# Graph 1's row scores, column scores, sums and first values placed inside graph 0's feed-forward part

## The edit

In the second turn alone, three pairs of row scores of graph 1 are made in place from q and k (a contraction over 32 rows in three terms, instead of over 96 rows of the stacked copies) right behind the first up product of graph 0. The fourth pair stays on the stacked copies and comes behind the fourth up product. The turning of the maxima moves between the second and third down products. Three of the four pairs of column scores, and the sums and first values of the first four heads (`both(0)`), move from behind to ahead of the transposes of x2. The first three exponentials move on ScalarE behind the fourth gelu. The filler ahead of the transposes goes from 16 to 6 products. Other banks are used, part of a weight split on VectorE and GpSimd is moved, and so are a stacking order and one DMA.

```diff
 # TensorE
+            def rows_ahead(pairs):
+                for k in range(NG):
+                    for t in range(NT):
+                        for n, (i, j) in enumerate(((0, 0), (0, 1), (1, 0))):
+                            for p in pairs:
+                                rows = slice(p * DH, (p + 1) * DH)
+                                last = mm(pair[B_AHEAD_AR[p]][:, k, t], qk[rows, 0, i, k, t * P:(t + 1) * P], qk[rows, 1, j, k, :],
+                                          start=n == 0, stop=n == 2, skip_group_check=True)
+                                if k == NG - 1 and t == NT - 1 and n == 2:
+                                    last.then_inc(sa_mm.sem, 1)
...
+            def up_and_down_ahead(graph, nxt):
+                up(0, B_FIRST_UP[0]).then_inc(up_mm.sem, 1)
+                pe.wait_ge(v_done.sem, v_done.at(nxt))
+                pe.wait_ge(qk_split.sem, qk_split.at(nxt))
+                rows_ahead((0, 1, 2))
+                up(1, B_FIRST_UP[1]).then_inc(up_mm.sem, 1)
+                pe.wait_ge(mx_a_done.sem, mx_a_done.at(nxt, 1))
+                up(2, B_FIRST_UP[2]).then_inc(up_mm.sem, 1)
+                up(3, B_FIRST_UP[3]).then_inc(up_mm.sem, 1)
+                pe.wait_ge(mx_a_done.sem, mx_a_done.at(nxt, 2))
+                pe.wait_ge(stacked_a[3].sem, stacked_a[3].at(nxt))
+                score_rows(3, B_AHEAD_AR[3]).then_inc(sa_mm.sem, 1)
+                pe.wait_ge(*split_of(W2A))
+                pe.wait_ge(act_split.sem, act_split.at(graph, 1))
+                pe.wait_ge(act_done.sem, act_done.at(graph, 2))
+                down(0)
+                pe.wait_ge(act_split.sem, act_split.at(graph, 2))
+                down(1)
+                pe.wait_ge(mx_a_done.sem, mx_a_done.at(nxt))
+                maxima_turned(B_AMT).then_inc(amt_mm.sem, 1)
+                pe.wait_ge(*split_of(W2B))
+                pe.wait_ge(act_split.sem, act_split.at(graph, 3))
+                down(2)
+                pe.wait_ge(act_split.sem, act_split.at(graph))
+                down(3)
+                pe.wait_ge(ashifted.sem, ashifted.at(nxt))
+                pe.wait_ge(stacked_a[0].sem, stacked_a[0].at(nxt))
+                pe.wait_ge(stacked_a[1].sem, stacked_a[1].at(nxt))
+                score_cols(0, B_AC[0]).then_inc(sta_mm.sem, 1)
+                pe.wait_ge(stacked_a[2].sem, stacked_a[2].at(nxt))
+                score_cols(1, B_AC[1]).then_inc(sta_mm.sem, 1)
+                pe.wait_ge(probs_a.sem, probs_a.at(nxt, 1))
+                score_cols(2, B_AC[2]).then_inc(sta_mm.sem, 1)
+                pe.wait_ge(probs_a.sem, probs_a.at(nxt, 3))
+                both(0)
...
                 if g2 is not None:
                     if opened(g2):
-                        idle(B_X, 16)
+                        idle(B_X2T, 6)
                     pe.wait_ge(ln_done[LN_M].sem, ln_done[LN_M].at(g2))
                     transposed(B_X2T, x2).then_inc(x2t_mm.sem, 1)
...
 # ScalarE
-                    gelu(3, B_UP[3]).then_inc(act_done.sem, 1)
-                    if opened(g2):
+                    gelu(3, up_banks[3]).then_inc(act_done.sem, 1)
+                    if opened(g2):
+                        for p in range(3):
+                            act_e.wait_ge(sta_mm.sem, sta_mm.at(g3, p + 1))
+                            exp_cols(p, B_AC[p]).then_inc(probs_a.sem, 1)
                         weights(LV)
...
 # VectorE
                     project(g3)
-                    weights(W2A, W2B)
+                    weights(W2A)
...
                     nc.vector.tensor_copy(act_hi[:, 0], act[:, 0]).then_inc(act_hi_done.sem, 1)
+                if opened(g2):
+                    dve.wait_ge(sa_mm.sem, sa_mm.at(g3, 1))
+                    maximum(0, B_AHEAD_AR[0]).then_inc(mx_a_done.sem, 1)
+                    dve.wait_ge(sa_mm.sem, sa_mm.at(g3, 2))
+                    maximum(1, B_AHEAD_AR[1]).then_inc(mx_a_done.sem, 1)
...
+                if opened(g2):
+                    dve.wait_ge(sa_mm.sem, sa_mm.at(g3, 3))
+                    maximum(2, B_AHEAD_AR[2]).then_inc(mx_a_done.sem, 1)
...
                 if opened(g2):
+                    weights(W2B)
+                    dve.wait_ge(sa_mm.sem, sa_mm.at(g3))
+                    maximum(3, B_AHEAD_AR[3]).then_inc(mx_a_done.sem, 1)
+                    dve.wait_ge(down_part.sem, down_part.at(g2, 1))
+                    dve.wait_ge(act_done.sem, act_done.at(g2))
+                    nc.vector.tensor_copy(act_hi[:, 0], act[:, 0]).then_inc(act_hi_done.sem, 1)
+                    dve.wait_ge(amt_mm.sem, amt_mm.at(g3))
+                    shift(H, bank(B_AMT)[0:H, 0, :]).then_inc(ashift.sem, 1)
                     weights(WF)
 # SyncE
-                        for h in ((0, 1, 2, 3) if opened(g2) else (2, 0, 1, 3)):
+                        for h in ((3, 0, 1, 2) if opened(g2) else (2, 0, 1, 3)):
                             stack(h, stack_a, stacked_a)
...
+                    if opened(g2):
+                        sp.wait_ge(ashift.sem, ashift.at(g3))
+                        sp.dma_start(stack_a[STK:TALL, 0, :, :].bitcast(F32), shift_a[0:H, :].bitcast(F32)).then_inc(ashifted.sem, 16)
 # GpSimd: the low part of LV goes behind the first two masks of the next turn
-                        weights(LQ, LK, LV)
+                        weights(LQ, LK)
...
+                if opened(g2):
+                    weights(LV)
```

More of the change, by code:

```diff
@@ L93, in opened, with ahead @@
     return graph == 0
+def ahead(graph):
+    return graph == 1
 def closing(graph):
@@ L222, in build @@
         last_rows = [leaky_s[:, p] for p in range(SLOTS)] + [act[:, 0:2]]
-        B_V, B_UP = (3, 0), (5, 4, 1, 3)
+        B_V, B_UP, B_FIRST_UP = (3, 0), (5, 4, 1, 3), (5, 4, 6, 7)
+        B_AHEAD_AR = (3, 0, 1, 0)
         B_RR, B_TN, B_AR, B_AC = (3, 0, 1, 3), (0, 0, 1, 0), (1, 3, 0, 3), (1, 0, 1, 3)
@@ L369, in body @@
                 if g2 is not None:
-                    if not opened(g2):
+                    if not opened(g2) and not ahead(g2):
                         sp.wait_ge(ashift.sem, ashift.at(g2))
@@ L536, in body @@
                         masked(1, nc.gpsimd).then_inc(probs1_done[0].sem, 1)
+                        if ahead(g2):
+                            pool.wait_ge(*split_of(LV))
                         pool.wait_ge(probs_a.sem, probs_a.at(g2, 3))
@@ L719, in body @@
             def body(g0, g1, g2, g3):
-                if g2 is not None:
+                if g2 is not None and not ahead(g2):
                     act_e.wait_ge(sta_mm.sem, sta_mm.at(g2, 1))
@@ L788, in body @@
                     copy(probs[:, :, 1], pair[B_TN[1]][:]).then_inc(probs_r.sem, 1)
+                up_banks = B_FIRST_UP if opened(g2) else B_UP
                 if g2 is not None:
@@ L792, in body @@
                     act_e.wait_ge(up_mm.sem, up_mm.at(g2, 1))
-                    gelu(0, B_UP[0]).then_inc(act_done.sem, 1)
+                    gelu(0, up_banks[0]).then_inc(act_done.sem, 1)
                 if g1 is not None:
@@ L798, in body @@
                     act_e.wait_ge(up_mm.sem, up_mm.at(g2, 2))
-                    gelu(1, B_UP[1]).then_inc(act_done.sem, 1)
+                    gelu(1, up_banks[1]).then_inc(act_done.sem, 1)
                     if opened(g2):
@@ L802, in body @@
                     act_e.wait_ge(up_mm.sem, up_mm.at(g2, 3))
-                    gelu(2, B_UP[2]).then_inc(act_done.sem, 1)
+                    gelu(2, up_banks[2]).then_inc(act_done.sem, 1)
                     if opened(g2):
@@ L1240, in body @@
                     nc.vector.tensor_copy(ident_b, ident[:]).then_inc(ident_low, 1)
-                if g3 is not None:
+                if g3 is not None and not opened(g2):
                     dve.wait_ge(sa_mm.sem, sa_mm.at(g3, 1))
                     maximum(0, row_banks(g3)[0]).then_inc(mx_a_done.sem, 1)
-                if g2 is not None:
+                if g2 is not None and not opened(g2):
                     dve.wait_ge(down_part.sem, down_part.at(g2, 1))
@@ L1708, in body @@
                     pe.wait_ge(x1t_split.sem, x1t_split.at(g2))
+                    if opened(g2):
+                        up_and_down_ahead(g2, g3)
+                if g2 is not None and not opened(g2):
                     up(0, B_UP[0]).then_inc(up_mm.sem, 1)
@@ L1721, in body @@
                     up(3, B_UP[3]).then_inc(up_mm.sem, 1)
-                    if opened(g2):
-                        pe.wait_ge(*split_of(W2A))
                     pe.wait_ge(act_split.sem, act_split.at(g2, 1))
@@ L1726, in body @@
                     down(0)
-                if g3 is not None and not opened(g3):
+                if g3 is not None and not opened(g3) and not opened(g2):
                     if ran(g3, 1):
@@ L1735, in body @@
                     rows(g3, 1)
-                if g2 is not None:
+                if g2 is not None and not opened(g2):
                     pe.wait_ge(act_split.sem, act_split.at(g2, 2))
                     down(1)
```

(18 more changed lines are left out.)

## The program it belongs to

```python
# layer 0: attention with masked values, then a feed-forward part
scores = q @ k.T / sqrt(32)                  # 8 heads of 32
attn = softmax(scores)
out = sum(((attn * (adj == r)) @ v[r]) for r in range(4))
x = ln(src + out @ Wo + bo, g1, beta1)
x = ln(x + gelu(x @ W1 + b1) @ W2 + b2, g2, beta2)        # x2 in the kernel
# layer 1
e = leaky_relu((x @ Lq) @ (x @ Lk).T)
h = softmax(where(adj > 0, e, -9e15)) @ (x @ Lv)
out = ln(concat([ln(h), x]) @ Wffn.T) + x
```

## The kernel as it stood

| | |
|---|---|
| three runs, us | 428.24, 429.12, 428.01 |
| the profiled execution's own time, us | 427.21 |
| its span on the slowest core, us | 425.3 (423.6 to 425.3 over the cores) |
| TensorE busy | 398.9 us, 94% |
| VectorE busy | 363.7 us, 86% |
| ScalarE busy | 264.0 us, 62% |
| GpSimd busy | 208.6 us, 49% |
| chain that ended last | TensorE 57%, VectorE 28%, ScalarE 4%, GpSimd 4%, issue 2%, DMA 2% |

### Profiler output for the unedited kernel

How to read it: one execution, slowest core, us unless ns; L and a number is a source line. 1 busy time by engine, 2 the same in 40 slices (tenths; PEclk the granted TensorE clock), 3 DMA queues, 4 the chain that set the end, 5 groups by cost and what they waited for, 6 DMA issues and landing times.

```text
span 425.3 us, 9699 instructions; the slowest of 8 cores (423.6 to 425.3 us)
## 1 busy us (share of the span) xinstructions
PE 398.9 (94%) x3748; PEld 346.8 (82%) x3748; DVE 363.7 (86%) x902; ACT 264.0 (62%) x553; POOL 208.6 (49%) x234
## 2 busy tenths in 40 slices
PE   8798989999999999999999899999999999999882
PEld 7668977899788986898888887898788977897771
DVE  5798984888899978998899879998899979886893
ACT  3354525796559763895479663995478654882830
POOL 3423478235763658255844558354934566261030
PEclk9999999999999999999999999999999999999997
DMA  7791823362162515172244406081335316000001
GB/s 182 172 253 61 209 68 86 90 145 79 26 151 57 156 39 135 41 172 77 67 110 99 131 22 165 12 198 52 94 84 131 93 27 149 2 25 2 2 25 33
DMA packets 29271, 39.58 MB, mean 93 GB/s; under 512 B 3816, under 2 KB 17952, under 8 KB 29088
## 3 DMA queue, kind: packets, MB, share of 16 engines
q1 hardware_dynamic: 29216, 38.88, 35.8%
HBM read 14.69 MB, written 2.10 MB: 39 GB/s over the span
## 4 chain that ended last, share of the span: by engine, by line
PE 57%; DVE 28%; ACT 4%; POOL 4%; issue 2%; DMA 2%; SPq 1%; POOLq 0%; DVEq 0%; ACTq 0%
PE pair L1308 29%; PE pair L1335 11%; DVE leaky_s L974 4%; PE pair L1359 4%; PE pair L1323 3%; PE pair L1474 3%; DVE stats L906 3%; PE pair L1428 3%; DVE mx_a L984 2%; DVE qk L990 2%; DVE pair L965 2%; PE pair L1349 2%; POOL rstd L480 2%; DVE x L921 2%; SPq L345 1%
## 5 line engine op out<-in xcount | busy, mean ns | idle before, releaser
L644 ACT ACTIVATE leaky_s<-leaky_s,low_r 128x256 f32<-128x256 f32 x124 | 61.4, 498 | 12.7 <-DVE low_r L974 11.8
L484 POOL TENSOR_TENSOR act_r_lo<-act,act_r_hi 128x512 fp32r<-128x512 f32 x32 | 44.9, 1405 | 45.2 <-DVE act_r_hi L1219 32.5
L478 POOL TENSOR_TENSOR rstd<-mv,eps 128x2 f32<-128x2 f32 x32 | 7.3, 228 | 93.8 <-DVE mv L910 93.8
L637 ACT ACTIVATE leaky_s<-pair 128x1024 f32<-128x1024 f32 x28 | 28.8, 1029 | 37.6 <-PE pair L1349 33.7
L331 POOL TENSOR_TENSOR probs<-probs,rel 128x512 f32<-128x512 f32 x28 | 33.1, 1202 | 16.5 <-DVE rel L1117 14.6
L632 ACT ACTIVATE probs<-pair 128x1024 f32<-128x1024 f32 (+1 forms) x30 | 30.2, 1010 | 16.9 <-PE pair L1359 16.5
L974 DVE CUSTOM_DVE_ANT_0 leaky_s<-pair,off_q 128x256 f32<-128x256 f32 x112 | 40.5, 417 | 0.0
L984 DVE TENSOR_REDUCE mx_a<-pair 128x4 f32<-128x1024 f32 x32 | 38.2, 1219 | 1.9 <-PE pair L1428 1.4
L965 DVE TENSOR_TENSOR pair<-pair,leaky_s 128x1024 f32<-128x1024 f32 x28 | 34.4, 1228 | 4.4 <-ACT leaky_s L637 4.3
L1359 PE MATMUL pair<-ident,leaky_s 128*128 128x128 f32 x248 | 32.3, 274 | 1.8 <-ACT v_a L632 1.5
L684 ACT ACTIVATE probs<-pair 128x1024 f32<-128x1024 f32 x32 | 31.8, 1024 | 2.7 <-PE pair L1464 2.6
(11 more groups left out here) (248 smaller groups left out, 1190.0 us busy)
## 6 DMA issues: line engine op xcount, KB each, us to landing
stack_a<-qk SPq DMA_DIRECT2D x84, 128.0 KB, 2.3
stack_r<-qk SPq DMA_DIRECT2D x84, 128.0 KB, 2.4
xt<-in_xT SPq DMA_DIRECT2D x8, 256.0 KB, 3.6
adj_a<-in_adjT SPq DMA_DIRECT2D x8, 256.0 KB, 3.4
xn<-in_x SPq DMA_DIRECT2D x8, 256.0 KB, 3.0
adj_q<-in_adj SPq DMA_DIRECT2D x8, 256.0 KB, 3.6
out<-n SPq DMA_DIRECT2D x7, 256.0 KB, 2.2
leaky_s<-in_w SPq DMA_DIRECT2D x3, 512.0 KB, 10.0
```

Of the source, the lines that this page charges most:

```text
L484: return nc.gpsimd.tensor_tensor(dst, src, hi, ALU.subtract)
L644: last = nc.scalar.activation(rows[:, k, t], rows[:, k, t], ACT.Exp, scale=-1.0, bias=low_r[:, p, k, t:t + 1], accum_out=den_r[:, t, k * G ...
```

## Expected

TensorE's order was taken to set the end: with column scores, exponentials, sums and filler ahead of the x2 transposes, lv moves from 71.36 to 73.6 us, 2.2 later; about 2.0 carried to the end gives 430.2 us, range 428.4 to 431.6.

## Timing with the edit

Slower: a run takes 0.7% more time than it did.

The changed kernel took 431.25 us (median of five runs, 431.10 to 432.70). The ratio to the kernel before is 1.007, 95% interval 1.0042 to 1.0098: slower by about 3.0 us, worked out as 0.007 times 428.24. Every ratio is taken against the kernel before on the same chip, from executions in the chip's faster state alone; there the kernel before had a median of 429.75 us on the chip of the second comparison and of 429.56 us on a third.

A forecast was written before the change was run, and what follows sets the result against it.

The forecast's parts named there:

- Ahead of the transposes stands a serial chain of exponentials and sums: Ahead of graph 0's x2 transposes: column scores from 56.7, exponentials until 61.7, sums to 63.5, filler to 64.9; transposes had started at 61.22.
- The table load, 1.28 us, is exposed on it: After the first column scores, ScalarE loads its table, 1.28 us, before three exponentials of 1.03 us, delaying the chain.
- TensorE mostly waiting: During ScalarE's table load, 1.28 us, and three exponentials of 1.03 us each, TensorE mostly waits, until 61.7 us.
- The filler saved is more than eaten: Ahead of the x2 transposes: 2.3 us of filler saved, outweighed by exposed table load and exponentials; lv 2.2 us later.
- From the transposes to lv: Transposes to lq 2.16 us, then lq 1.66, lk 1.42, column scores 0.6, exposed exponential 1.03, sums 1.8; lv at 73.6.
- Behind lv nothing absorbs it: After lv, nothing idles long enough to absorb the 2.2 us delay, so about 2.0 us is carried to the end.

The follow-up runs named there:

- second comparison: The changed kernel run again as it is, against the kernel before on the chip of three of the follow-up runs: 431.57 us, ratio 1.0043 (1.0030 to 1.0056).

## Looking back

### Why the prediction was right in its direction and wrong in its size and its reasons

The measured change is +3.0 us (ratio 1.007, 1.0042 to 1.0098), +1.8 us in a second comparison (1.0043, 1.0030 to 1.0056); the forecast was +2.0 us. As a ratio, 1.0047, that lies inside both intervals, but 1.0 us under the first figure, and it came as near as it did by luck: one term of its sum measured nothing, and another, which it lacked, made up for it.

**Main cause.** TensorE now waits twice with nothing to do, 0.64 and 1.11 us, for exponentials of graph 1 that the change puts ahead of graph 0's x2 transposes, and behind these waits its granted clock fell from 1.00 to 0.50 on four of eight cores. The first sums and values took 3.41 us on one of these, in place of 1.93 on a core that kept its clock. Graph 0's lv projection, which comes behind graph 1's last sums and is here the mark of how late the turn is, came 2.2 to 2.7 us late on those cores, counted from graph 0's first up product, and 0.76 us late on three of the others. The metric is the slowest core, and in each of the five runs that was one with a low mean clock, 0.986 to 0.989 (the mean also holds dips elsewhere). The 0.76 us are the second part of the cost: a serial stretch of exponentials, sums and, on the chain, six filler products of 1.54 us, which starts the transposes 1.9 us later or more on every core. Moving the same six fillers from behind the sums into the two waits, with nothing else changed, kept the clock at 1.00 there on all eight cores and gave a ratio of 0.998 (0.9960 to 0.9995). So the order of the products is not what costs; the empty waits and the filler behind them are. Either remedy alone was not enough: with the waits filled and the filler left, 1.0034; without the filler and with the waits empty, 1.0071 (on another chip, against the kernel before there).

**"Ahead of the transposes stands a serial chain of exponentials and sums": right.** The chain of waits after runs through just these: 2.89 us of exponentials, 1.93 us of sums, 1.54 us of filler.

**"The table load, 1.28 us, is exposed on it": wrong, a term of the sum that measured nothing.** On core 4 it ran at 53.62 us, right behind the last gelu, while TensorE did down products; the first exponential came at 59.40 us. In the kernel before it also ran right behind ScalarE's instruction before it, the high part of x2, which ended at 62.51 us; that this came behind the transposes made the load look like a part of the exponentials. The Trainium skill ("ScalarE: Activation LUTs", What ACT_TABLE_LOAD costs) puts a load at about 1283 ns. The trace agrees, 1.28 us; only its place was misjudged. With the column scores 0.4 us earlier than the forecast 56.7, at 56.3 us, this is why lv came 0.76 us late on a core at full clock and not 2.2.

**"TensorE mostly waiting" was priced as waiting only: the step that failed.** The forecast put the clock at nothing. The same waits brought it down, which cost 1.5 to 1.9 us at lv on four cores, and so lv was 2.2 to 2.7 us late on those: near the forecast 2.2, but by luck, as two errors offset each other. That waiting does this was shown apart: the kernel before, with 6 fillers in place of 16 and nothing moved, let TensorE wait 2.73 us, lost clock on all eight cores and took 1.0033 of the time (1.0018 to 1.0049). The Trainium skill ("TensorE: Matmul & The Clock Gate", What's actually happening) has the clock at half rate by default and lets activity release it. The traces agree with the half rate and the full one: ahead of the waits the clock was 1.00 of 2.4 GHz, behind them 0.50.

**"The filler saved is more than eaten": right, but the filler that was left belonged to the cost.** The forecast counted the six remaining fillers at 1.4 us as given. They took 1.54 us on the chain, and on core 5 x2 was ready at 60.39 us, before the sums ended at 61.80 and the fillers began.

**From the transposes to lv: right in length, not in path.** The forecast had 8.7 us from the start of the transposes to lv, and a full-clock core took 8.9, with the fourth exponential exposed as forecast (TensorE waited 1.11 us for it). But on that core the chain goes from lq and lk through their split and five DMA issues to the stack copies, and it is these, not lv, for which TensorE waits next, by 0.17 us.

**"Behind lv nothing absorbs it": borne out where lv was moved by filler alone, not seen in the changed kernel's cores at full clock.** With the waits filled and with no, six or twelve fillers ahead of the transposes, lv started at 29.3, 30.7 and 32.0 us from the first up product, and the kernel took 0.9978, 1.0034 and 1.0065 of the time before. But in the changed kernel's second comparison the cores with a mean clock of 0.994 or more averaged 425.4 us, against 425.6 before, so their 0.76 us at lv left no trace at the end; why is not shown.

**Open.** How much of the measured 3.0 us is the clock's and how much the order's cannot be told apart by adding: filling the waits gave back 0.9% without the filler and only 0.1% with it, which lies within the noise. Both figures hold late copies of stacks. With the waits filled and the filler left, a later turn took 47.2 to 48.0 us on all cores, where seven of eight had 46.2 to 46.6 before, and on core 6 TensorE waited 1.2 us there for such a copy. Without the filler and with the waits empty, one came 4.09 us behind its issue in the changed turn itself, on a core that had kept its clock. Why those copies came late in some kernels and on some cores was not tried.

### What to carry to other kernels

Price a new wait of TensorE twice, once for its length and once for the clock of what runs behind it, and look at every core's granted clock, since the slowest core is the metric. Put filler products into the wait itself; behind it, on the chain, they cost their full time here (1.54 us) and came too late for the clock. When work is moved across a layer norm to fill its time, check that the moved work has no serial chain of its own on another engine.

### What the runs showed of the hardware

Two waits as short as 0.64 and 1.11 us, with one pair of column scores of 0.74 us between, were enough for the granted clock to fall to 0.50, on four of eight cores in one execution and five in another; the other cores, with the same waits, kept 1.00. With such dips the same program on eight cores gave spans from 424.2 to 429.4 us in one execution. A table load of ScalarE can run ahead of the semaphore on which its first activation waits: 53.62 us against 59.40. It does not always: on the same core the load for the gelus, at 45.59 us, started only behind 2.79 us of idle time that ended with the product that the first gelu reads. Copies of 128 KB that mostly land in 2.3 us took 4.09 and 4.16 us at two places, and TensorE waited 1.4 and 1.2 us for them.
